# Group statistics on the scalar engine: one pass over two tiles, placed in three of four steps

### What does this kernel compute?

```python
def _L0_conv_ref(x, W, b):
    u = jnp.mean(x, axis=1, keepdims=True)
    var = jnp.var(x, axis=1, keepdims=True, ddof=1)
    s = jnp.sqrt(var)
    n_x = (x - u) / (s + EPS)                      # EPS = 1e-6
    n_x = jnp.einsum('bchw,oc->bohw', n_x, W) + b[None, :, None, None]
    return x * n_x

def _gn(v, G=32, eps=1e-5):                        # mean and variance of 4 channels x all pixels
    ...
    return ((g - m) / jnp.sqrt(s + eps)).reshape(v.shape)

x = x + _L0_conv_ref(_gn(x), L0_conv_W, L0_conv_b)
```

### What was edited?

ScalarE's statistics are taken in pairs of tiles: one Identity pass and one Square pass over two tiles (2 x 1024 columns, the two buffers given as one strided operand), 46 tiles in 46 passes instead of 40 tiles in 80. The passes are placed in steps whose number modulo 4 is 1, 2 or 3, none in a step of phase 0, where the set's squared sum is taken; the two insertions of a pass ahead of `sum_sq` and between the two `piece` operations are gone. VectorE keeps 18 tiles instead of 24. In the statistics of the second batch the four tiles formerly turned back to ScalarE are not. The lead with which statistics loads are planned is 1 step instead of 2, and buffers are handed out in another order (`ORDER`).

```diff
@@ -30,11 +30,11 @@
 
 PIVOT_STEP = 0
 STATS_UNTIL = 58
-STATS_DVE = 24
+STATS_DVE = 18
 FIRST_DVE = 42
 FILL_STEPS = 6
 FILL_DVE_UNTIL = 3
-GIVEN_BACK = 4
+ACT_PHASES = (1, 2, 3)
 CHAIN_STEPS = 3
 
 LAG_VAR = SPLIT
@@ -46,7 +46,7 @@
 LAG_STORE = LAG_SPREAD + 3
 NORM_LEAD = 1
 LEAD = 3
-STATS_LEAD = 2
+STATS_LEAD = 1
 STORE_STEPS = 2
 DROP_STEPS = 2
 LOAD_GAP = 0.64
@@ -80,7 +80,7 @@
     return const, pick.reshape(P, -1).astype(mybir.dt.np(BF16)), np.eye(P, dtype=np.float32)
 
 
-def plan_statistics(slots, dve, until, free_phases):
+def plan_statistics(slots, dve, until, free_phases, act_phases):
 
 
 
@@ -90,11 +90,16 @@
     for d in range(dve - 1):
         step = places[d * len(places) // (dve - 1)]
         begun.append((step, "dve", [step]))
-    passes = 2 * (slots - dve)
-    at = [PIVOT_STEP + 1 + p * (until - PIVOT_STEP - 1) // passes for p in range(passes)]
-    begun += [(at[p] + 0.5, "act", at[p:p + 2]) for p in range(0, passes, 2)]
+    passes = slots - dve
+    free = [t for t in range(PIVOT_STEP + 1, until) if t % SPLIT in act_phases]
+    at = [free[p * len(free) // passes] for p in range(passes)]
+    begun += [(at[p] + 0.5, "act", at[p:p + 2]) for p in range(0, passes, 2) for _ in range(2)]
     begun.sort()
     return Plan(begun)
+...
+ORDER = [(p + 36) % BUFFERS for p in range(BUFFERS)]
 
 
 class Places:
@@ -122,7 +127,7 @@
         self.span = span
         self.buffer = {}
         for k in range(len(kept)):
-            self.put(("stats", drops + k), k)
+            self.put(("stats", drops + k), ORDER[k])
         for s in streamed:
             self.put(("stream", s), min(self.free("stream", s), key=lambda p: self.room(p, ("stream", s))[0]))
         for i in range(drops):
@@ -156,7 +161,7 @@
         return before, after
 
     def free(self, kind, i):
-        found = [p for p in range(BUFFERS) if min(self.room(p, (kind, i))) >= 0]
+        found = [p for p in ORDER if min(self.room(p, (kind, i))) >= 0]
         assert found, (kind, i, self.span[kind, i])
         return found
 
@@ -176,19 +181,11 @@
             yield other, -int((start - o_start) // self.slots) if other != tenant else 1
 
 
-def plan_filling(plan, until, latest, given_back):
-
-
-
-    later = [i for i, engine in enumerate(plan.engine) if engine == "dve" and plan.begin[i] > 2 * until]
-    back = {later[(2 * k + 1) * len(later) // (2 * given_back)] for k in range(given_back)}
-
-    def turned(i, engine, steps):
-        if engine == "act" and steps[-1] < until:
-            return None, "dve", [min(steps[0], latest)]
-        return (None, "act", [steps[0], steps[0]]) if i in back else (None, engine, steps)
-
-    return Plan([turned(i, engine, steps) for i, (engine, steps) in enumerate(zip(plan.engine, plan.steps))])
+def plan_filling(plan, until, latest):
+...
+    return Plan([(None, "dve", [min(steps[0], latest)]) if engine == "act" and steps[-1] < until else (None, engine, steps)
+                 for engine, steps in zip(plan.engine, plan.steps)])
 
 
 class Plan:
@@ -198,11 +195,17 @@
         self.steps = [steps for _, _, steps in begun]
         self.index = [self.engine[:i].count(e) for i, e in enumerate(self.engine)]
         self.bn_slots, self.act_slots = self.engine.count("dve"), self.engine.count("act")
-
-    def at(self, step, engine):
-
-        return [(i, p) for i, steps in enumerate(self.steps) if self.engine[i] == engine
-                for p, t in enumerate(steps) if t == step]
+        act = [i for i, engine in enumerate(self.engine) if engine == "act"]
+        self.pairs = [tuple(act[a:a + 2]) for a in range(0, self.act_slots, 2)]
+
+    def at(self, step):
+
+        return [i for i, steps in enumerate(self.steps) if self.engine[i] == "dve" and step in steps]
+
+    def passes_at(self, step):
+
+        return [(a, which) for a, (i, _) in enumerate(self.pairs)
+                for which, t in enumerate(self.steps[i]) if t == step]
 
 
 def norm_gate_kernel(nc, x, w, bias, const, pick, ident, out):
@@ -215,10 +218,10 @@
     drops = slots - KEPT
     assert slots * SLOT == pixels
 
-    plan = plan_statistics(slots, STATS_DVE, STATS_UNTIL, range(3, SPLIT))
-    first_plan = plan_statistics(slots, FIRST_DVE, STATS_UNTIL, range(SPLIT))
+    plan = plan_statistics(slots, STATS_DVE, STATS_UNTIL, (3,), ACT_PHASES)
+    first_plan = plan_statistics(slots, FIRST_DVE, STATS_UNTIL, range(SPLIT), range(SPLIT))
     assert len(plan.begin) == len(first_plan.begin) == slots
-    second_plan = plan_filling(plan, FILL_STEPS, FILL_DVE_UNTIL, GIVEN_BACK)
+    second_plan = plan_filling(plan, FILL_STEPS, FILL_DVE_UNTIL)
     places = Places(slots, kept_slots, streamed_slots, plan)
 
     def plan_of(n):
@@ -228,7 +231,7 @@
         return sum(plan_of(m).bn_slots for m in range(n))
 
     def act_before(n):
-        return sum(2 * plan_of(m).act_slots for m in range(n))
+        return sum(plan_of(m).act_slots for m in range(n))
 
     with ExitStack() as ctx:
         def sb(name, shape, dt=F32):
@@ -252,7 +255,7 @@
         norm_scalars = columns_sb[:, 4:6]
 
         bn = sb("bn", [P, 2 * second_plan.bn_slots, 6])
-        act_sums = sb("act_sums", [P, 2, max(plan.act_slots, first_plan.act_slots)])
+        act_sums = sb("act_sums", [P, 2, max(len(plan.pairs), len(first_plan.pairs))])
         gn = sb("gn", [P, 16])
         new_scalars = sb("new_scalars", [P, 4])
 
@@ -325,7 +328,7 @@
         piece_b_done = sem("piece_b_done")
         pieces_done = sem("pieces_done")
 
-        SUM_SQ_AFTER = 1
+        SUM_SQ_AFTER = 0
         GN_STEPS = 18
         GN_STEP = slots - 6
 
@@ -404,7 +407,7 @@
                 if of.engine[i] == "dve":
                     sp.wait_ge(bn_done, bn_before(n) + (of.index[i] + 1))
                 else:
-                    sp.wait_ge(act_done, act_before(n) + 2 * (of.index[i] + 1))
+                    sp.wait_ge(act_done, act_before(n) + 2 * (of.index[i] // 2 + 1))
 
             def wait_buffer_free(tenant, b):
 
@@ -522,16 +525,18 @@
 
             def statistics(n, step, of, count):
 
-                for i, which in todo[:count]:
-                    data = wait_stats_data(act, n, i)
-                    a = of.index[i]
+                for a, which in todo[:count]:
+                    for i in of.pairs[a]:
+                        wait_stats_data(act, n, i)
+                    low, high = sorted(places.buffer["stats", i] for i in of.pairs[a])
                     if a == 0 and which == 0:
                         act.wait_ge(bn_done, bn_before(n) + 1)
                     done = 2 * a + which
-                    if n > 0 or done >= 2:
-                        act.wait_ge(act_done, act_before(n) + (done - 1))
-
-                    nc.scalar.activation(unused[:, which, :], data, (ACT.Identity, ACT.Square)[which], bias=pivot_of(of),
+                    if n > 0 or done >= 1:
+                        act.wait_ge(act_done, act_before(n) + done)
+
+                    nc.scalar.activation(unused[:, :, :], tiles[:, low:high + 1:high - low, :],
+                                         (ACT.Identity, ACT.Square)[which], bias=pivot_of(of),
                                          scale=-1.0, accum_out=act_sums[:, which, a:a + 1]).then_inc(act_done, 1)
                 del todo[:count]
 
@@ -586,7 +591,7 @@
                 of = plan_of(b + 1)
                 for step in steps(own, before, nxt):
                     if nxt:
-                        todo.extend(of.at(step, "act"))
+                        todo.extend(of.passes_at(step))
                     if own:
                         act.wait_ge(normed, b * slots + step + 1)
                         if before or step >= 2:
@@ -604,7 +609,6 @@
                     if (done := set_behind(step, LAG_FIT, b, own, before)) is not None:
                         act.wait_ge(factor_done, done)
                         nc.scalar.activation(piece[:, :], factor[:, :], ACT.Identity, scale=at["rows_bc"]).then_inc(piece_a_done, 1)
-                        statistics(b + 1, step, of, 1)
                         act.wait_ge(rest_done, done)
                         nc.scalar.activation(piece[:, :], factor[:, :], ACT.Identity, scale=at["rows_c"]).then_inc(piece_b_done, 1)
                     if (done := set_behind(step, LAG_VAR, b, own, before)) is not None:
@@ -640,8 +644,8 @@
                 dve.wait_ge(bn_done, bn_before(n) + of.bn_slots)
                 nc.vector.bn_aggr(gn[:, 0:2], bn_of(of)[:, 0:2 * of.bn_slots, :].rearrange("p a b -> p (a b)"))\
                     .then_inc(gn_gathered, 1)
-                dve.wait_ge(act_done, act_before(n) + 2 * of.act_slots)
-                nc.vector.reduce_sum(gn[:, 2:4], act_sums[:, :, 0:of.act_slots], AXIS_X).then_inc(gn_gathered, 1)
+                dve.wait_ge(act_done, act_before(n) + of.act_slots)
+                nc.vector.reduce_sum(gn[:, 2:4], act_sums[:, :, 0:len(of.pairs)], AXIS_X).then_inc(gn_gathered, 1)
 
             def invert_root(n):
 
@@ -706,7 +710,7 @@
```

(2 more changed lines are left out.)

### Where does the old version spend its time?

One profiled execution on the slowest core, in us unless ns is written; L12 is line 12 of the kernel. 1 busy time (PEld: TensorE's weight loads), 2 busy tenths in 40 slices (PEclk: granted clock), 3 DMA queues, 4 the chain that ended last, 5 costly groups with the idle time before them and its releaser, 6 DMA issues.

```text
span 1872.7 us, 67650 instructions
## 1 busy us (share of the span) xinstructions
PE 1694.3 (90%) x28706; PEld 917.6 (49%) x28706; DVE 1694.4 (90%) x2000; ACT 1481.5 (79%) x2634; POOL 1456.2 (78%) x1684
## 2 busy tenths in 40 slices
PE   0079999999999999999999999999999999999998
PEld 0045555555555555555555555555555555555553
DVE  5678898999989998999989999899999999888887
ACT  5689997888878887898879889788887988744442
POOL 0068788888888888888888887888887888888885
PEclk9999999999999999999999999999999999999999
DMA  9989999999999999999999999999999999854775
GB/s 375 409 315 362 369 366 336 394 391 399 365 330 416 383 396 349 356 414 384 385 339 396 396 391 374 326 409 390 392 354 356 416 376 391 302 214 183 271 267 219
DMA packets 183037, 667.33 MB, mean 356 GB/s; under 512 B 20560, under 2 KB 20944, under 8 KB 182736
## 3 DMA queue, kind: packets, MB, share of 16 engines
q1 hardware_dynamic: 109008, 394.54, 57.3%
q10 hardware_dynamic: 73728, 268.47, 35.7%
HBM read 394.49 MB, written 268.44 MB: 354 GB/s over the span
## 4 chain that ended last, share of the span: by engine, by line
PE 59%; DVE 15%; DMA 7%; issue 6%; POOL 5%; ACT 4%; SPq 2%; ACTq 0%; POOLq 0%; DVEq 0%
PE proj_ps L768 35%; PE sums_ps L756 14%; PE factor_ps L742 11%; DVE scaled L667 5%; DMA tiles<-x 4%; DVE bn L712 4%; DVE bn L713 4%; DMA out<-tiles 3%; SPq L432 2%; POOL tiles L477 2%; DVE tiles L681 2%; POOL tiles L466 1%; ACT unused L534 1%; ACT squares L594 1%; POOL sum_sq L491 0%
## 5 line engine op out<-in xcount | busy, mean ns | idle before, releaser
L768 PE MATMUL proj_ps<-scaled,w_t 128*32 128x512 f32 x8192 | 985.0, 598 | 0.1
L477 POOL TENSOR_SCALAR tiles<-tiles,columns_sb 128x1024 f32<-128x1024 f32 x512 | 575.6, 1124 | 225.6 <-DVE tiles L681 221.3
L681 DVE SCALAR_TENSOR_TENSOR tiles<-proj_ps,columns_sb,tiles 128x1024 f32<-128x1024 f32 x512 | 643.5, 1257 | 70.8 <-PE proj_ps L768 69.4
L534 ACT ACTIVATE unused<-tiles,bn 128x1024 uint8<-128x1024 f32 x560 | 635.1, 1134 | 0.0
L466 POOL TENSOR_SCALAR tiles<-tiles,columns_sb 128x1024 f32<-128x1024 f32 x512 | 618.5, 1208 | 14.8 <-DMA tiles<-x 13.8
L667 DVE TENSOR_TENSOR scaled<-tiles,factor_ps 128x1024 f32<-128x1024 f32 x512 | 619.0, 1209 | 9.6 <-PE factor_ps L742 5.5
L594 ACT ACTIVATE squares<-tiles 128x1024 f32<-128x1024 f32 x512 | 537.6, 1050 | 68.8 <-PE sums_ps L756 32.2
L756 PEld LDWEIGHTS sums_ps<-tiles,const_sb 128*32 128x32 f32 x8192 | 245.0, 110 | 310.5 <-issue 264.6
L768 PEld LDWEIGHTS proj_ps<-scaled,w_t 128*32 128x32 f32 x8192 | 213.5, 109 | 360.6 <-issue 306.5
L742 PE MATMUL factor_ps<-pieces,pick_sb 128*128 128x128 bf16 x4096 | 317.3, 220 | 69.5 <-DVE scaled L667 53.0
L756 PE MATMUL sums_ps<-tiles,const_sb 128*32 128x128 f32 x8192 | 318.8, 273 | 7.4 <-ACT squares L594 7.1
(11 more groups left out here) (58 smaller groups left out, 769.4 us busy)
## 6 DMA issues: line engine op xcount, KB each, us to landing
tiles<-x SPq DMA_DIRECT2D x752, 512.0 KB, 8.9
out<-tiles ACTq DMA_DIRECT2D x512, 512.0 KB, 7.1
const_sb<-const SPq DMA_DIRECT2D x1, 86.0 KB, 2.0
scaled<-w SPq DMA_DIRECT2D x1, 64.0 KB, 2.1
scaled<-ident SPq DMA_DIRECT2D x1, 64.0 KB, 2.1
pick_sb<-pick SPq DMA_DIRECT2D x1, 8.0 KB, 1.8
columns_sb<-bias SPq DMA_DIRECT2D x1, 0.5 KB, 2.1
```

Of the source, the lines that this page charges most:

```text
L477: nc.gpsimd.tensor_scalar(place(s), place(s), 1.0, out_shift[:, 0:1], ALU.mult, ALU.add).then_inc(finished, 1)
L534: nc.scalar.activation(unused[:, which, :], data, (ACT.Identity, ACT.Square)[which], bias=pivot_of(of), scale=-1.0, accum_out=act_sums[:, ...
L681: nc.vector.scalar_tensor_tensor(out=place(s), in0=proj_ps[:, s % 2, :], scalar=gate_shift[:, 0:1], in1=place(s), op0=ALU.add, op1=ALU.mul ...
L768: mm = nc.tensor.matmul(proj_ps[q:q + 32, s % 2, h:h + BANK], w_t[:, q:q + 32], scaled[:, s % 2, h:h + BANK], start=True, stop=True)
```

### What were the times without the change?

| | |
|---|---|
| Median of 3 runs | 1874.91 us (1874.62 to 1876.18) |
| The profiled execution's own time | 1874.49 us |
| Its span in the trace | 1872.7 us |
| Busy share of the span | PE 90%, DVE 90%, ACT 79%, POOL 78% |
| Granted TensorE clock | 1.0 (2.4 GHz) all through |
| DMA | 667.33 MB, mean 356 GB/s over the span |
| From 900 to 1100 us | PE 192.33, DVE 188.83, ACT 172.38, POOL 165.52 us busy; 59 gates (L681); DMA busy share 1.00, 377 GB/s |
| From 1700 to 1800 us (no statistics) | PE 100.00, DVE 87.19, ACT 47.30 us busy; DMA share 0.69 |
| ACT piece (L606), 128 columns | 402 ns |
| ACT squares (L594), 1024 columns | 1050 ns |
| DMA from issue to landing, median | loads 8.9 us, stores 7.1 us |

### Faster or slower?

The kernel needs nearly the same time, 0.39% less.

The changed kernel took 1866.41 us (median of 8 runs, 1864.44 to 1873.84), the kernel before 1874.76 us beside it (8 runs): ratio 0.9961, with a 95% interval of 0.9945 to 0.9977. That is 8.4 us faster, where 25 us were forecast, and inside the range. The profiled execution's span is 1864.8 us, against 1872.7 us.

A forecast was written before the change was run, and what follows sets the result against it. TensorE was taken as the bound at 3.28 us per tile, held up mainly by VectorE's scaling. 1875 - 31 (stalls saved) + 6 (ScalarE blocking, later loads) = 1850 us, 8 in 10 between 1826 and 1884.

The forecast's parts named there:

- The bound: Steady part: TensorE bounds at 3.28 us per tile, its largest real wait VectorE's scaling, 6.0 us in 200 us.
- Six stalls fewer in seven batches, 31 us: Statistics steps: VectorE's two-tile steps fall from nine to three per batch, saving six stalls of 0.75 us in each.
- The first of the seven batches: First batch with statistics: counted in the seven batches, each saving six stalls of 0.75 us.
- ScalarE's pass over two tiles: ScalarE statistics: 1.134 + 0.73 + 0.187 = 2.05 us per pass; 46 passes cost 94 us a batch against 106.
- each pass blocks for 2 us: ScalarE: room on average, but each pass blocks the root chain and squares for 2 us in three steps of four.
- 6 us given back for ScalarE's blocking and late loads together: Whole run: 6 us taken back for ScalarE's blocking passes, a wait in the fit step and loads starting one step later.
- The fill: Start of the kernel: 42 tiles on the vector engine as before, so its time stays.
- Slower through late loads, 1897 us: Statistics steps: passes wait 1 us for data, TensorE loses 0.05 us in each of 448 steps; slower had chance 0.21.

### Why the forecast had the direction right and the size wrong

The change was forecast to take 25 us off 1875 us, by lightening VectorE, which held TensorE up. It took off 8.4 us (ratio 0.9961, 0.9945 to 0.9977). Below, the excess of a step is what TensorE takes for its tile beyond the pace that it has when nothing holds it up.

- **The bound: right.** TensorE's pace without any hold-up was put at 3.28 us per tile, and what kept it from that pace at steps in which VectorE takes statistics of two tiles. Before, each batch from the second to the seventh has nine such steps, and each lengthened TensorE's step by 0.84 us (forecast 0.75 us). With VectorE's share alone put back from 18 to 24 tiles the nine came back and the kernel took 1878.3 us, ratio 1.0012 to the kernel before. So the gain comes from VectorE's six tiles, and the paired passes give no time themselves.
- **Six stalls fewer in seven batches, 31 us: wrong by what remained, and the largest miss.** Two-tile steps did fall from nine to three, which alone would be 5.0 us a batch; the excess of these places fell from 7.5 to 4.6 us, by 2.9 us. ScalarE's 46 passes do not fit into the 43 steps of the three phases one by one, so steps 19 and 38 have two (and step 1, where it cost 0.2 us at most). A two-tile pass takes 1.99 us, and two of them behind each other make the next squares and the squared sum late; VectorE waits for that sum with its scaling behind it, and TensorE for the scaling. Moving VectorE's two-tile steps elsewhere left 1.9 us at each of the two places and 1867.9 us in all; giving VectorE 20 tiles, so that steps 19 and 38 have one pass, removed both and took 1854.2 us.
- **The first of the seven batches was counted like the others: wrong.** Before, four of VectorE's tiles were turned to ScalarE there, so four of the nine two-tile stalls were not there to be saved. What was there were 7.4 us of excess behind the four steps with both passes of such a tile, and these went with the change: batch 0 took 219.7 us instead of 225.3 us. Its gain of 5.6 us is near the 4.5 us counted, but by luck. The forecast had no term for these four tiles.
- **ScalarE's pass over two tiles: 1.99 us measured, without reading the accumulator, where 1.86 us were worked out.** 1024 more columns cost 0.86 us (1989 - 1134 ns), not 0.73. The slope meant, between the 402 ns of 128 columns and the 1050 ns of 1024, gives 0.74 us, and it was drawn between two different operations. The Trainium skill, "ScalarE: Activation LUTs", section "What ACT_TABLE_LOAD costs", gives an ACTIVATE with one bias operand per partition about 280 ns + 0.833 ns per column; an estimate from this is 1986 ns at 2048 columns, and the trace agrees with 1989 ns. The engine still had room on average, as forecast; what failed was to take "each pass blocks for 2 us" as an average, where it matters by step, and some steps get two.
- **6 us given back for ScalarE's blocking and late loads together: far too little.** The two places with two long passes take 2.2 us of each batch (2.04 and 1.81 us where 0.84 us were due), 15 us in seven batches. Late loads are seen in steps 53 to 58 of a batch: their excess was 13.7 us in seven batches against 4.5 us before, 9.2 us more. With only half of each store written the kernel took 1854.5 us, 12 us less than the changed kernel, each batch took 217.0 us, and nothing waited for a load from 300 to 1700 us.
- **The fill, the stretch in which the first batch's statistics are gathered, stays as it is: wrong.** Its VectorE tiles are the same, but its ScalarE tiles are pairs too, and its loads are planned otherwise. One load waits 7.7 us for a pair's two buffers (2.7 us at most before), DMA moves 280 instead of 413 GB/s from 10 to 20 us, and the first normalisation starts at 103.4 us instead of 100.4 us. With the pairs kept, but the lead of the statistics loads at 2 steps and the planned hold after a store at 1, DMA moved 414 GB/s there and it started at 100.2 us. Up to the first projection the loss is 6.1 us. With batch 0 the gain up to batch 1 was -0.5 us, where 4.5 us had been counted.
- **Slower through late loads, 1897 us: did not happen, but its mechanism is there,** at a fraction of the size. That the lead of one step is its cause is not supported: with VectorE's two-tile steps moved and the same lead, steps 53 to 58 had 0.1 us of excess; and with the lead at 2 steps, and the planned hold after a store shortened to make room, the kernel took 1898.5 us, and normalisation waited 59.5 us for loads instead of 20.9 us.

The main cause of the measured outcome: VectorE's six tiles moved away are worth 5.0 us a batch, and of this ScalarE's two places with two long passes take back 2.2 us and late loads 1.1 us (9.3 - 3.7 us, over batches 1 to 5). By this sum 1.7 us a batch are left; measured are 1.6 us a batch, 8.0 us in batches 1 to 5. The start up to the first projection lost 6.1 us, batch 0 gained 5.6 us, and what comes behind batch 5 gained 0.3 us. Together that is, within rounding, the 7.9 us between the two spans, 1872.7 and 1864.8 us; the medians differ by 8.4 us.

The placement in three steps of four earned its keep: with passes in all four steps no step had two, yet every set with a pass beside its squared sum paid 0.7 to 1.7 us, and the kernel took 1919.6 us.

What stays open: why loads around steps 53 to 58 are late. With other steps for VectorE's tiles, and so another order of loads and buffers, the lateness was gone at 218.8 us per batch with all stores; with 20 tiles on VectorE it was smaller at a faster pace, 216.4 to 218.5 us per batch. So it hangs on the plan of buffers and the load of DMA together, and which holding of a buffer is at fault was not tested. Open too is whether it is the second pass in a step or the fourth in a set of four steps that costs.

### What carries over to other kernels?

Where work is spread over steps and engines wait for each other in order, count it per step and not per batch: a few steps with two long instructions can take back much of what the average saves. Here 44 passes instead of 46 took off another 12 us, more than the whole change had; about a third of that was the crowded steps, the rest loads that were less late, so a small shift of work can also move what it was not aimed at. Before making instructions longer on an engine that feeds a short chain every few steps, look at what stands behind them in its order. When two engines are late in the same step, the delays can hide each other, so pulling them apart need not gain anything: here it gained nothing (1867.9 against 1866.4 us).

### What did the runs show of the hardware?

ScalarE took both buffers of a pair as one strided operand, whether they start 4 kilobytes apart within a partition, side by side, or up to 48: all passes over 2048 columns took 1986 to 2003 ns from 900 to 1100 us, and the accumulator read once, 187 ns, instead of twice. All DMA engines were busy at a share of 1.00 at 377 GB/s before, and at 0.99 at 382 GB/s after, in the same 200 us: a busy share of 1.00 at 377 GB/s was not the end of what DMA could carry here. With 20 tiles on VectorE the shortest batch took 216.4 us for its 94 loads and 64 stores of 0.524 MB, which is 383 GB/s.
